# Attention scores and maxima with 50 rows, in two row halves of TensorE

### What is the reference?

```python
def _L0_attn_ref(embeddings, Wq, bq, Wk, bk, Wv, bv):
    x = embeddings.reshape(b * t, c)
    q = x @ Wq.T + bq
    k = x @ Wk.T + bk
    v = x @ Wv.T + bv
    scale = jnp.asarray(c, dtype=x.dtype) ** 0.5
    att = jax.nn.softmax(q @ k.T / scale, axis=-1)
    y = (att @ v).reshape(b, t, -1)
    return jnp.tile(y, (1, 1, HEADS))
...
h = _L0_tok_ref(x)
h = h + _L0_attn_ref(_layernorm(h, axis=-1), ...)
```

### Which lines change?

The packs grow from 48 to 50 rows: the two rows of the maxima (zeros for the queries, ones for the keys) move to rows 32 and 33, so that 50 rows are contracted and they fit in one half of the 128 rows. Queries stand in both halves (rows 0 to 49 and 64 to 113); keys stand in the one or the other half by the parity of their block. A pair of score products takes one key tile from each half, and the order of the halves within the pair changes from step to step; a maxima product uses the half of its key block. The maxima are copied into both halves. The unread products around and between the first maxima change in number and width, and the loop over the blocks is unrolled on TensorE.

```diff
@@ -34,7 +34,9 @@
 TOK = TILES * P
 HD = 16
 VC = 32
-KS = 66
+KS = 3 * HD + 2
+HALF = P // 2
+MAXROW = 2 * HD
 FI = 704
 FK = 6
 BLK = 16
@@ -194,7 +196,7 @@
         ln1 = nxt("ln1", [P, CT, D])
         ln1T = nxt("ln1T", [P, KD, CW])
         qkv = nxt("qkv", [P, CT, 3 * HD])
-        kq_pack = nxt("kq_pack", [P, 2, CT, 3 * HD])
+        kq_pack = nxt("kq_pack", [P, 2, CT, KS])
         seg_max = nxt("seg_max", [P, CT])
         seg_sum = nxt("seg_sum", [P, CT])
         seg_rec = nxt("seg_rec", [P, CT])
@@ -336,6 +338,15 @@
             nc.tensor.matmul(outp, st_hi, mv_lo, start=False, stop=False)
             return nc.tensor.matmul(outp, st_lo, mv_hi, start=False, stop=stop)
 
+        def half_rows(a):
+
+            return slice(a * HALF, a * HALF + KS)
+
+        def key_tile(j, a):
+
+
+            return 2 * CT * (j // CT) + a * CT + j % CT
+
         def segments(eng, scores, step):
 
 
@@ -716,19 +727,21 @@
                     segment_scores(i + 1, 1 - u)
                 if proj:
                     act.wait_ge(s["packsT_ps"], c + 1)
-                    A(kT[0:48, bass.ds(c * CW, CW)], ps[0:48, 7, :], ACT.Copy)
-                    A(qT[0:48, bass.ds(c * CW, CW)], ps[0:48, 6, :], ACT.Copy).then_inc(s["packsT_ready"], 1)
+                    A(kT[half_rows(1 - u), bass.ds(c * CW, CW)], ps[0:KS, 7, :], ACT.Copy)
+                    A(qT[half_rows(0), bass.ds(c * CW, CW)], ps[0:KS, 6, :], ACT.Copy)
+                    A(qT[half_rows(1), bass.ds(c * CW, CW)], ps[0:KS, 6, :], ACT.Copy).then_inc(s["packsT_ready"], 1)
 
             segments(act, segment_scores, segment_step)
             stage_end(act, 1)
 
             def place_queries(c):
-                A(q_st[0:48, :], qT[0:48, bass.ds(c * CW, CW)].bitcast(F32), ACT.Copy).then_inc(s["qst_ready"], 1)
+                A(q_st[:, :], qT[:, bass.ds(c * CW, CW)].bitcast(F32), ACT.Copy).then_inc(s["qst_ready"], 1)
 
             def copy_maxima(c):
 
                 act.wait_ge(s["negT_ps"], c + 1)
-                A(qT[64:66, bass.ds(c * CW, CW)], ps[0:2, 5, :], ACT.Copy).then_inc(s["qmax_ready"], 1)
+                A(qT[MAXROW:MAXROW + 2, bass.ds(c * CW, CW)], ps[0:2, 5, :], ACT.Copy)
+                A(qT[HALF + MAXROW:HALF + MAXROW + 2, bass.ds(c * CW, CW)], ps[0:2, 5, :], ACT.Copy).then_inc(s["qmax_ready"], 1)
 
             def attend(c, prev, ahead, place):
                 for j in range(NJ):
@@ -964,15 +977,14 @@
         def _(dve):
             V = nc.vector
             od = Order(dve, s["dve_order"])
-            V.memset(kT[0:96, :].bitcast(F32), 0.0)
-            V.memset(qT[0:96, :].bitcast(F32), 0.0)
-            V.memset(q_st[0:96, :].bitcast(F32), 0.0)
+            V.memset(qT[:, :].bitcast(F32), 0.0)
+            V.memset(kq_pack[:, 0, :, MAXROW:MAXROW + 2], 0.0)
+            V.memset(kq_pack[:, 1, :, MAXROW:MAXROW + 2], 1.0)
             V.memset(half_pi[:, :], HALF_PI)
             V.memset(to_round[:, 0:1], ROUND)
             V.memset(to_round[:, 1:2], -ROUND)
             od.step(V.memset(v1[:, :, :], 0.0))
-            od.step(V.memset(v1[:, :, HD:HD + 1], 1.0))
-            V.memset(kT[64:66, :].bitcast(F32), 1.0).then_inc(s["packs_zeroed"], 1)
+            V.memset(v1[:, :, HD:HD + 1], 1.0).then_inc(s["packs_zeroed"], 1)
             od.settle()
 
             for name in ("o_used", "gu_used", "acc_used"):
@@ -1034,8 +1046,8 @@
                     V.tensor_copy(kp[:, :, 0:HD].bitcast(F32R), k)
                     V.tensor_copy(qp[:, :, HD:2 * HD].bitcast(F32R), q)
                     V.tensor_copy(v1[:, bass.ds(c * CT, CT), 0:HD], qkv[:, :, 2 * HD:3 * HD])
-                    od.step(V.tensor_copy(kp[:, :, 2 * HD:3 * HD].bitcast(F32R), k))
-                    V.tensor_tensor(qp[:, :, 2 * HD:3 * HD], q, qp[:, :, 0:HD], ALU.subtract)
+                    od.step(V.tensor_copy(kp[:, :, MAXROW + 2:KS].bitcast(F32R), k))
+                    V.tensor_tensor(qp[:, :, MAXROW + 2:KS], q, qp[:, :, 0:HD], ALU.subtract)
                     V.tensor_tensor(kp[:, :, HD:2 * HD], k, kp[:, :, 0:HD], ALU.subtract).then_inc(s["packs_ready"], 1)
 
             segment_scores(0, 0)
@@ -1570,7 +1582,7 @@
                     ins.then_inc(s["attn_ready"], 1)
                 if proj:
                     if not att:
-                        whole_array(4, 2 * P)
+                        whole_array(4, CW)
                     pe.wait_ge(s["ln_ready"], c + 1)
                     for k in range(KD):
                         for t in range(CT):
@@ -1581,7 +1593,7 @@
                     if not proj:
                         whole_array(4, CW)
                 elif proj:
-                    whole_array(1, P)
+                    whole_array(1, 2 * P)
                 if proj:
                     pe.wait_ge(s["lnT_ready"], c + 1)
                     pe.wait_ge(s["packsT_ready"], c + 1)
@@ -1590,14 +1602,15 @@
                             ins = M(ps[:, 6, t * 48:(t + 1) * 48], ln1T[:, k, t * P:(t + 1) * P], wqkv_sb[:, k, :],
                                     start=k == 0, stop=k == KD - 1)
                     ins.then_inc(s["qkv_ready"], 1)
-                    whole_array(4, 2 * P)
+                    whole_array(4, 2 * P if ahead else CW)
                     wait_alone(pe, s["packs_ready"], c + 1)
                     for t in range(CT):
-                        T(ps[0:48, 7, t * P:(t + 1) * P], kq_pack[:, 1, t, :])
-                        ins = T(ps[0:48, 6, t * P:(t + 1) * P], kq_pack[:, 0, t, :])
+                        T(ps[0:KS, 7, t * P:(t + 1) * P], kq_pack[:, 1, t, :])
+                        ins = T(ps[0:KS, 6, t * P:(t + 1) * P], kq_pack[:, 0, t, :])
                     ins.then_inc(s["packsT_ps"], 1)
 
             segments(pe, segment_scores, segment_step)
+            whole_array(4, CW)
             stage_end(pe, 1)
 
 
@@ -1605,7 +1618,8 @@
 
                 t, kc = n // CHUNKS, n % CHUNKS
                 pe.wait_ge(s["max_free"], c * 3 * MAXG + n + 1)
-                M(ps[:, 5 + n % 3, :], q_st[0:KS, t * P:(t + 1) * P], kT[0:KS, kc * CW:(kc + 1) * CW],
+                rows = half_rows(kc % 2)
+                M(ps[:, 5 + n % 3, :], q_st[rows, t * P:(t + 1) * P], kT[rows, kc * CW:(kc + 1) * CW],
                   start=True, stop=True).then_inc(s["max_scores"], 1)
 
             def transpose_maxima(c):
@@ -1617,10 +1631,10 @@
             def scores(c, j):
 
 
-                for a in range(2):
-                    kt = 2 * j + a
-                    ins = M(ps[:, 2 * (j % 2) + a, :], kT[0:KS, kt * P:(kt + 1) * P],
-                            qT[0:KS, bass.ds(c * CW, CW)], start=True, stop=True)
+                for a in (0, 1) if j % 2 else (1, 0):
+                    kt, rows = key_tile(j, a), half_rows(a)
+                    ins = M(ps[:, 2 * (j % 2) + a, :], kT[rows, kt * P:(kt + 1) * P],
+                            qT[rows, bass.ds(c * CW, CW)], start=True, stop=True)
                 ins.then_inc(s["st_ready"], 1)
 
             def transpose_output(c):
@@ -1654,21 +1668,22 @@
                         transpose_output(c - 1)
                     pe.wait_ge(s["p_ready"], c * NJ + j + 1)
                     for a in range(2):
-                        kt = 2 * j + a
+                        kt = key_tile(j, a)
                         ins = M(ps[VC * a:VC * (a + 1), 4, :], v1[:, kt, :], probs[:, j % 2, a, :], start=j == 0, stop=j == NJ - 1)
                     ins.then_inc(s["p_used"], 1)
 
+            whole_array(4, 2 * P)
             pe.wait_ge(s["qst_ready"], 1)
             for n in range(3 * MAXG):
                 for_maxima(0, n)
-                if n >= 3 * MAXG // 2:
-                    whole_array(4, P)
+                whole_array(4, P + HALF)
             whole_array(4, CW)
             transpose_maxima(0)
             whole_array(4, 2 * P)
             pe.wait_ge(s["qmax_ready"], 1)
             scores(0, 0)
-            attention(pe, attend)
+            for c in range(CHUNKS):
+                attend(c, c > 0, c < CHUNKS - 1, c < CHUNKS - 2)
             pe.wait_ge(s["oT_ready"], CHUNKS)
             transpose_output(CHUNKS - 1)
             stage_end(pe, 2)
```

### What did one profiled run look like?

One profiled execution on the slowest core, in us unless ns is written; L12 is line 12 of the kernel. 1 busy time (PEld: TensorE's weight loads), 2 busy tenths in 40 slices (PEclk: granted clock), 3 DMA queues, 4 the chain that ended last, 5 costly groups with the idle time before them and its releaser, 6 DMA issues.

```text
span 1695.4 us, 23795 instructions
## 1 busy us (share of the span) xinstructions
PE 1474.0 (87%) x8000; PEld 1152.4 (68%) x8000; DVE 1159.6 (68%) x2183; ACT 669.8 (40%) x968; POOL 549.1 (32%) x484
## 2 busy tenths in 40 slices
PE   5889996868695969684589999999999999999998
PEld 4754442435363636363468888888888888999997
DVE  5657774677777786864465666676676667877875
ACT  2324555232323233322211243443344346767773
POOL 1001222000101010006475234454445436666651
PEclk8969998889798979795789999999999999999999
DMA  3310001000000000000020145445445546777773
GB/s 119 130 39 0 0 1 53 1 0 1 13 1 12 0 12 0 12 1 16 29 72 20 59 149 143 129 120 147 145 100 153 143 116 205 221 224 212 220 229 119
DMA packets 53575, 142.77 MB, mean 84 GB/s; under 512 B 19410, under 2 KB 35922, under 8 KB 48068
## 3 DMA queue, kind: packets, MB, share of 16 engines
q1 hardware_dynamic: 29332, 112.48, 18.7%
q0 software_dynamic: 24192, 29.64, 9.6%
HBM read 118.47 MB, written 26.25 MB: 85 GB/s over the span
## 4 chain that ended last, share of the span: by engine, by line
PE 62%; DVE 15%; issue 12%; ACT 5%; DMA 3%; POOL 2%; SPq 1%; DVEq 0%; ACTq 0%; POOLq 0%
PE ps L335 8%; PE ps L337 8%; PE ps L336 8%; PE ps L1740 5%; PE ps L1658 4%; PE ps L1702 4%; PE ps L1885 4%; PE ps L1886 4%; PE ps L1888 3%; PE ps L1717 3%; PE ps L1622 3%; PE ps L1535 2%; DMA tabs_n<-table 2%; PE ps L1608 2%; DVE w L1436 1%
## 5 line engine op out<-in xcount | busy, mean ns | idle before, releaser
L335 PE MATMUL ps<-u_hi,w_hi 128*128 128x256 f32 (+2 forms) x968 | 336.9, 348 | 15.1 <-DVE prod_t L1456 8.4
L337 PE MATMUL ps<-u_hi,w_lo 128*128 128x256 f32 (+2 forms) x968 | 331.5, 342 | 0.0
L336 PE MATMUL ps<-u_lo,w_hi 128*128 128x256 f32 (+2 forms) x968 | 331.3, 342 | 0.0
L679 POOL DMA_INDIRECT acc<-e_rows,scatter_ids x110 | 193.6, 1760 | 298.5 <-ACT e_rows L917 194.0
L335 PEld LDWEIGHTS ps<-u_hi,w_hi 128*128 128x128 f32 x968 | 183.1, 189 | 40.3 <-DVE prod_t L1456 8.8
L1456 DVE TENSOR_TENSOR prod_t<-act_t,ps 128x512 f32<-128x512 f32 x138 | 94.7, 686 | 156.5 <-ACT act_t L895 156.1
L337 PEld LDWEIGHTS ps<-u_hi,w_lo 128*128 128x128 f32 x968 | 183.7, 190 | 23.1
L336 PEld LDWEIGHTS ps<-u_lo,w_hi 128*128 128x128 f32 x968 | 183.3, 189 | 21.4
L895 ACT ACTIVATE act_t<-ps 128x512 f32<-128x512 f32 x138 | 82.1, 595 | 270.3 <-PE ps L337 270.3
L1885 PE MATMUL ps<-w,hid_hi 128*128 128x256 f32 x552 | 154.2, 285 | 0.0
L1886 PE MATMUL ps<-w,hid_hi 128*128 128x256 f32 x552 | 153.2, 283 | 0.0
(11 more groups left out here) (289 smaller groups left out, 2907.8 us busy)
## 6 DMA issues: line engine op xcount, KB each, us to landing
raw_w<-e_w SPq DMA_DIRECT2D x39, 1416.0 KB, 6.0
raw_w<-e_w SPq DMA_DIRECT2D x39, 768.0 KB, 4.6
xT<-x_cols SPq DMA_DIRECT2D x6, 512.0 KB, 5.8
h<-x_rows SPq DMA_DIRECT2D x6, 512.0 KB, 6.6
u_dram<-x SPq DMA_DIRECT2D x6, 512.0 KB, 2.6
acc<-h SPq DMA_DIRECT2D x6, 512.0 KB, 2.6
out<-acc SPq DMA_DIRECT2D x5, 512.0 KB, 7.3
x_rows_g<-u_dram,gather_ids POOLq DMA_INDIRECT x110, 3.0
```

The source lines that it names most:

```text
L335: nc.tensor.matmul(outp, st_hi, mv_hi, start=start, stop=False)
L336: nc.tensor.matmul(outp, st_hi, mv_lo, start=False, stop=False)
L337: return nc.tensor.matmul(outp, st_lo, mv_hi, start=False, stop=stop)
L679: nc.gpsimd.indirect_dma_start(acc, bass.IndirectOffsetOnAxis(ap=scatter_ids[:, n:n + 1], axis=0), e_rows[:, t, :], None, compute_op=ALU.a ...
```

### How long did it take before?

| what | value |
|---|---|
| median of three runs | 1695.11 us (1691.95 to 1696.52) |
| the profiled execution | 1697.21 us, span in the trace 1695.4 us |
| TensorE (PE) busy | 1474.0 us, 87% of the span |
| VectorE (DVE) busy | 1159.6 us, 68% |
| ScalarE (ACT) busy | 669.8 us, 40% |
| first maxima, then six blocks of attention | 101.4 to about 276 us of the span |
| reductions of the maxima, line 1083 | 144 of 683 ns, 90.3 us |

### What did the forecast say?

The prediction took TensorE to bound the attention, whose chain sets the end of the stage. It summed 15.2 + 6.4 - 3 - 1 = 17.6 us saved from 1695, predicting 1678 us, range 1669 to 1691.

### Faster or slower?

The edit hardly moved the run time (-0.33%).

| | before | after |
|---|---|---|
| median of 20 runs each | 1693.84 us | 1689.49 us (1685.09 to 1692.86) |
| ratio to before, 95% interval | | 0.9967 [0.9952, 0.9982] |
| profiled execution's span | 1695.4 us | 1689.9 us |
| first maxima start | 101.41 us | 107.85 us |
| copy of the first maxima ends | 119.85 us | 133.26 us |

What follows compares the result with a forecast made beforehand.

Steps and rivals of the forecast that it cites:

- The halves work side by side: In the attention, neighbouring 50 row products in different halves overlap; 32 steps without maxima save 0.2 us each, 6.4 us.
- VectorE takes over in the steps with maxima: In the attention, VectorE's reductions limit forty maxima steps, which fall from 2.35 to about 1.97 us: 15.2 us less.
- The second copy of the maxima: On ScalarE, 0.59 us more in each of five attention blocks where it is already tight: 3 us lost.
- The fillers between the first maxima: Larger fillers ahead of and between the first maxima let TensorE fall behind VectorE at the lower clock: about 1 us lost.

### Why was the prediction wrong in size and right in direction?

Forecast were 17.6 us less, 1678 us; measured were 4.35 us less, 1689.49 us. The gain in the attention came nearly as forecast; what failed are the costs ahead of it.

**The halves work side by side: right.** It was forecast that neighbouring products with 50 rows in different halves overlap. In the trace a step without maxima fell from 1.65 to 1.41 us (0.24, forecast 0.2), and with all products put in one half the kernel took 1703.5 and 1704.7 us, 14.6 us more than the changed one. The Trainium skill, TensorEngine Tiling (Array Packing), Key Properties, says that different tiles can load weights and multiply in parallel. The traces agree: where fillers of 50 rows stood in the other half among the first maxima, their weights started to load at 105.17 us, with the product of the first half. From the end of the first maxima's copy to the next stage the changed kernel took 141.5 us, the kernel before 156.8, and the one with a single half 156.9.

**VectorE takes over in the steps with maxima: right, the size a little too large.** Forecast was 1.97 us for such a step, measured 2.06 (two steps in 4.12 us), with VectorE's reductions now in the chain of waits. The forecast let VectorE's 1.82 us of work pass with 0.1 to 0.2 us for the hand-over through three banks; it needs 0.24. That is 40 x 0.09 = 3.6 us less gain. The whole attention behind the first block's maxima gave 15.3 us; forecast, with ScalarE's second maxima copy taken off, were 15.2 + 6.4 - 3 = 18.6.

**The second copy of the maxima: right, as read from the trace.** It was priced at its own 0.59 us in each of five blocks, 3 us. The step in which it falls takes 2.02 us (from 203.02 to 205.04) where its neighbours without maxima take 1.41: 0.6 us. No run left this copy out.

**The fillers between the first maxima: this step failed.** They were priced at "about 1 us", as a matter of a low clock. Measured, the first maxima took 6.4 us more (7.0 with the second copy of the maxima behind them), at the upper clock (granted 1.00 from 110 to 130 us), and without the fillers the kernel was 8.2 us faster, of which 7.3 us stand in these maxima in the traces. The cost is the turn between half and whole array, twice for each of 24 products: a pair takes 0.94 us, where a pair of the same widths without turns takes 0.57 and VectorE's pace is 0.61. That is about 0.19 us for a turn; the weights no longer load beside the product before them (the loader stands still for 0.23 or 0.24 us first). Two runs show that it is this and not the fillers' width: with fillers of the same 192 columns in the other half of the array the products were 0.60 us apart and the kernel 9.2 us faster; with these whole array fillers in the kernel before, whose maxima products have 66 rows, the time was the same (ratio 0.9989 [0.9963, 1.0015]). In that trace the first maxima took 1.3 us more, as five pairs ran at the lower clock: that is the cost that the forecast had in mind, at about the size it gave it. The Trainium skill, TensorEngine Tiling (Array Packing), Key Properties, says that a change of the tiling mode, not just of the tile, drains TensorE. The trace agrees in that the next weights load only once the product is through, at about 0.19 us for a turn here.

**The second copy of the queries in the first stage: not in the forecast at all, the other failed step.** The forecast held only the second copy of the maxima; the first stage stood at nothing. ScalarE makes the other one, 0.59 us, in front of the transposed weights that TensorE waits for, once in each of six blocks; TensorE's wait in one such block was 2.05 us with it and 1.18 before. With it left out (the upper half then has no queries) the kernel was 7.4 us faster, all of it in the first stage, though the copies alone are 3.5 us; what makes up the rest isn't shown. Against the kernel before, the first maxima start about 5 us later (105.2 us on average of four traces with the copy, 100.1 of two of the kernel before; 6.4 us in the profiled pair).

**The main cause of the measured outcome** is one gain of 15.3 us, the overlap of the two halves in the attention (taken away: 14.6 us slower), most of which goes to two costs that the change brings: the turns between half and whole array among the first maxima (7 us against the kernel before; 8.2 us faster without the fillers) and the second query copy ahead of them (a start about 5 us later; 7.4 us faster without the copy). 15.3 - 7.0 - 5.1 leaves 3.2 us; measured were 4.35, and the start and the rest of the program scatter by more than the difference. With the fillers and the query copy both left out the median was 1676.55 us, near the 1678 us that had been forecast. That nearness is luck and no support for the forecast: its sum had both kept and held 1 us for them, and its gain in the attention was 3 us too large. Four of the ten runs of that kernel stayed at 1690 to 1694 us with a lower granted clock (0.919 to 0.924 against 0.932 to 0.936), for which no cause is shown.

### What carries over to other kernels?

In this kernel two products of 50 rows in different halves of the array ran side by side, but each turn between half and whole array among the first maxima cost TensorE about 0.19 us at the upper clock. Give fillers the same halves as the products that they stand among, or leave them out where another engine sets the pace; here leaving them out was as good (1681.3 us, and 1680.3 with half array fillers), and the half array fillers didn't keep the clock up. In the attention both kernels also go between scores and output products of 128 rows and 32 columns in every step; what that costs was not taken apart. A second copy of an operand is priced where it stands in its engine's order, not by that engine's share of the span. Before a term is called small, count how often it occurs: 48 turns and six copies used up most of the gain of 72 steps.

### What was not expected of the hardware?

- Turning between a 50 row product in one half and a 128 row product: a pair took 0.94 us, with the weight loader idle for 0.23 to 0.24 us before each load, at a granted clock of 1.00. Between products of 66 and 128 rows a pair took 0.57 us at that clock, with the weights loading beside the product before.
- Fillers of 50 rows in the other half kept TensorE busy for 9.99 of 10 us (110 to 120), yet the granted clock fell to 0.52, the lower level for nearly all of it; with fillers of the whole array between the same products it was 1.00 from 110 to 130 us.
- The first maxima at a lower granted clock (0.66 from 110 to 130 us, without fillers) were faster than with fillers at 1.00: 16.0 instead of 23.6 us from their start to their transposing.
- With two halves in turn TensorE waited 1.8 us in 40, and the granted clock stayed at 1.00.
